# One index copy per gathered unit, lighter first bodies, and attention's first layer as one product of stacked rows

**Trace summary.** How to read it: one execution, slowest core, us unless ns; L and a number is a source line. 1 busy time by engine, 2 the same in 40 slices (tenths; PEclk the granted TensorE clock), 3 DMA queues, 4 the chain that set the end, 5 groups by cost and what they waited for, 6 DMA issues and landing times.

```text
span 1036.3 us, 23781 instructions
## 1 busy us (share of the span) xinstructions
PE 952.3 (92%) x6027; PEld 813.1 (78%) x6027; DVE 724.5 (70%) x2842; ACT 509.5 (49%) x1665; POOL 531.8 (51%) x627
## 2 busy tenths in 40 slices
PE   5699999999999999989999999999989988888886
PEld 3688898989899888877788887788878666666664
DVE  7467567766667666657788888888877666666665
ACT  8255445544545555545655556555655333333332
POOL 4766767676767666766677775677452000000000
PEclk9799889998989999989999999999999999999998
DMA  4511111111111111111111111212145110010010
GB/s 135 181 23 28 25 26 27 26 27 27 29 27 27 27 27 26 27 27 29 34 33 30 33 32 28 43 33 44 30 42 33 29 40 20 20 40 20 21 40 0
DMA packets 104431, 36.73 MB, mean 35 GB/s; under 512 B 92099, under 2 KB 101700, under 8 KB 104388
## 3 DMA queue, kind: packets, MB, share of 16 engines
q1 hardware_dynamic: 87236, 27.42, 10.6%
q0 software_dynamic: 17152, 8.82, 8.3%
HBM read 20.91 MB, written 0.73 MB: 21 GB/s over the span
## 4 chain that ended last, share of the span: by engine, by line
PE 45%; POOL 15%; DVE 15%; issue 11%; DMA 9%; ACT 3%; POOLq 1%; DVEq 0%; SPq 0%; ACTq 0%
PE bank_r L720 15%; POOL fetched L524 15%; DMA fetched<-emb,stage_idx 8%; PE bank_n L720 6%; PE bank_r L713 3%; DVE keep_t L1353 3%; DVE az_t L1349 3%; PE bank L740 3%; PE bank_z L720 3%; PE bank L733 3%; DVE m_t L1327 3%; PE bank_z L713 3%; PE bank L734 2%; PE bank_n L713 2%; DVE bank_n L1329 2%
## 5 line engine op out<-in xcount | busy, mean ns | idle before, releaser
L524 POOL DMA_INDIRECT fetched<-emb,stage_idx x516 | 493.1, 956 | 180.4 <-issue 139.9
L1059 ACT ACTIVATE r_t<-bank_r,bias_col 128x64 f32<-128x64 f32 (+1 forms) x316 | 103.9, 332 | 237.4 <-PE bank_r L720 234.7
L720 PEld LDWEIGHTS bank_r<-keep_t,minus_r 128*128 128x128 f32 x832 | 129.9, 194 | 101.2 <-DVE keep_t L1353 90.2
L720 PE MATMUL bank_r<-keep_t,minus_r 128*128 128x64 f32 (+1 forms) x832 | 175.3, 295 | 33.1 <-DVE keep_t L1353 23.4
L1332 DVE SCALAR_TENSOR_TENSOR m_t<-bank_n,bias_col,r_t 128x64 f32<-128x64 f32 (+1 forms) x322 | 98.4, 308 | 145.9 <-ACT r_t L1059 117.3
L720 PE MATMUL bank_n<-state,gw 128*128 128x64 f32 (+1 forms) x832 | 182.6, 304 | 0.4 <-DVE state L1372 0.2
L720 PE MATMUL bank_r<-v_t,gw 128*128 128x64 f32 (+1 forms) x832 | 171.7, 291 | 1.0 <-DVE v_t L1368 0.2
L720 PE MATMUL bank_z<-state,gw 128*128 128x64 f32 (+1 forms) x832 | 163.9, 281 | 0.0
L720 PEld LDWEIGHTS bank_r<-v_t,gw 128*128 128x128 f32 x832 | 129.1, 197 | 12.7 <-DVE v_t L1365 5.4
L1088 ACT ACTIVATE n_t<-bank_n 128x128 f32<-128x128 f32 (+1 forms) x408 | 102.7, 252 | 69.5 <-DVE bank_n L1339 42.9
L1059 ACT ACTIVATE z_t<-bank_z,bias_col 128x64 f32<-128x64 f32 (+1 forms) x316 | 104.0, 332 | 55.8 <-PE bank_z L720 46.5
(11 more groups left out here) (187 smaller groups left out, 1233.1 us busy)
## 6 DMA issues: line engine op xcount, KB each, us to landing
ring<-state SPq DMA_DIRECT2D x158, 64.0 KB
mult<-att_dram SPq DMA_DIRECT2D x71, 128.0 KB, 3.1
fetched<-emb,stage_idx POOLq DMA_INDIRECT x516, 2.4
ring<-sparse SPq DMA_DIRECT2D x16, 256.0 KB
gw<-gate_w SPq DMA_DIRECT2D x1, 768.0 KB, 5.3
aw<-att_w SPq DMA_DIRECT2D x2, 256.0 KB, 3.6
att_dram<-ring SPq DMA_DIRECT2D x4, 128.0 KB, 2.3
ring<-ints SPq DMA_DIRECT2D x1, 411.0 KB, 3.6
```

The source lines that it names most:

```text
L524: return nc.gpsimd.indirect_dma_start(out=dst, out_offset=None, in_=emb[:, :], in_offset=bass.IndirectOffsetOnAxis(ap=idx, axis=0))
L720: last = mm(to[:, lo:lo + width], w_of(mode), h[:, at:at + width], start=False, stop=True, skip_group_check=True)
L1059: last = A(to[:, at:at + width], x, ACT.Sigmoid, bias=bias(mode, g))
```

**Timings so far.**

| | before |
|---|---|
| time, median of 3 runs | 1039.76 us (1038.65 to 1040.29) |
| profiled execution | 1038.02 us |
| its span | 1036.3 us |
| PE busy | 952.3 us (92%) |
| DVE busy | 724.5 us (70%) |
| ACT busy | 509.5 us (49%) |
| POOL busy | 531.8 us (51%) |
| chain that ended last | PE 45%, POOL 15%, DVE 15%, issue 11%, DMA 9%, ACT 3% |

**Task.**

```python
B, T, E, NF = 256, 200, 32, 2            # D = E * NF = 64
hist_emb = emb[hist_item].reshape(B, T, NF * E)
def step(h, inp):                        # GRU, lengths mask the steps
    r = sigmoid(i_r + h_r)
    z = sigmoid(i_z + h_z)
    n = tanh(i_n + r * h_n)
    h_new = (1.0 - z) * n + z * h
    ...
ai = concatenate([q, keys, q - keys, q * keys], axis=-1)   # keys: the GRU's outputs
h = relu(ai @ w1 + b1)
h = relu(h @ w2 + b2)
s = softmax(mask(h @ w3 + b3))
...
z = av * sigmoid(i_z + h_z)              # AUGRU, av is the score of the step
h_new = (1.0 - z) * h + z * n
```

**Patch.** The x1 units are copied and gathered one at a time, each with a copy of its own indices. In the first body only x1 is gathered; the first two units of group 1 move to a phase of their own, ALONE_SECOND, every later x2 unit moves one body later, and the last one goes to SOFT_1. In the preamble the first turns move ahead of the idle products, of which four are left; several memsets move to an earlier place on VectorE, and the bias parts into body 0. In SOFT_1 and in the phases with an AUGRU the attended keys lie in the lower half only: there VectorE writes query times key into the upper half of a tile, ScalarE copies the keys into its lower half, and one product with a stacked weight replaces the two of layer one, after the seed of the z gate.

```diff
--- before.py
+++ after.py
@@ -74,12 +74,13 @@
 ALONE = Phase((GG,), False, S, 0, S, 0, first=("x1",), second=("x2",))
-ALONE_FIRST = replace(ALONE, att_before=0, second=("x22",))
+ALONE_FIRST = replace(ALONE, att_before=0, second=())
+ALONE_SECOND = replace(ALONE, second=("x22",), name="second")
 ALONE_RESET = replace(ALONE, reset=((1, 0),), second=("x22",))
 ALONE_BOTH = replace(ALONE, name="both")
-ALONE_LAST = replace(ALONE, second=("x2", "x3a"))
+ALONE_LAST = replace(ALONE, second=("x3a", "x2"))
 WIDE_1 = Phase((GG, GG), False, 2 * S, 0, S, 0, first=("x3",), second=("x2",), turns=(3, 5))
-SOFT_1 = Phase((GG, GG), False, 2 * S, 0, 2 * S, 0, first=("x3",), reset=((0, 0),), soft=0)
+SOFT_1 = Phase((GG, GG), False, 2 * S, 0, 2 * S, 0, first=("x3", "x2"), reset=((0, 0),), soft=0)
 MIX_2 = Phase((AG, AG), True, 2 * S, 0, 2 * S, 0, first=("x3",), second=("x22",))
 MIX_2_LAST = replace(MIX_2, second=())
 SOFT_2 = Phase((AG, AG), True, 2 * S, 2, 2 * S, 0, first=("x3", "x4"), reset=((0, 1), (1, 0)), soft=1)
...
@@ -328,14 +332,15 @@
             def loop(phase, low, high):
                 with eng.Fori(0, high - low) as i:
-                    one(phase, eng.snap(limited(low + i, 0, 4 * BODIES)))
+                    one(phase, eng.snap(limited(low + i, 2, 4 * BODIES)))
             one(ALONE_FIRST, 0)
-            loop(ALONE, 1, plan.before)
+            one(ALONE_SECOND, 1)
+            loop(ALONE, 2, plan.before)
             one(ALONE_RESET, plan.before)
             loop(ALONE_BOTH, plan.s2, e[0] - 2)
-            one(ALONE_LAST, eng.snap(e[0] - 2), WIDE_1)
-            one(WIDE_1, eng.snap(e[0] - 1), SOFT_1)
+            one(ALONE_LAST, eng.snap(limited(e[0] - 2, 7, BODIES)), WIDE_1)
+            one(WIDE_1, eng.snap(limited(e[0] - 1, 8, BODIES)), SOFT_1)
             one(SOFT_1, e[0], MIX_2)
             loop(MIX_2, e[0] + 1, e[1] - 1)
             one(MIX_2_LAST, eng.snap(e[1] - 1))
@@ -358,6 +363,11 @@
             return phase.plain and not (phase is SOFT_4 and u < 2)
+
+        def low_pair(phase, u):
+
+
+            return phase.aug or (phase is SOFT_1 and u >= 2)
         def bias(mode, g):
...
@@ -547,16 +557,18 @@
                                stage_idx[:, f, 2 * k + i:2 * k + i + 1]).then_inc(s_pair[f], 16)
             pool.wait_ge(s_table, 1)
-            stage(((0, 1), (1, 1)), 0, 0)
+            stage(((0, 1),), 0, 0)
+            stage(((1, 1),), 0, 4)
             pool.wait_ge(s_stage[0], 1)
             fetch(0)
+            pool.wait_ge(s_stage[1], 1)
             fetch(1)
             pool.wait_ge(s_misc, 1)
             for c in range(2):
                 for f in range(2):
                     gather(target[:, c, f * E:(f + 1) * E], misc_idx[:, c, f:f + 1]).then_inc(s_target, 16)
             pool.wait_ge(s_table, NG)
-            stage(((0, 2), (1, 2)), 0, 8)
+            stage(((0, 2),), 0, 8)
             plan = Plan(pool)
             e = plan.e
@@ -570,13 +582,13 @@
                 out = []
                 for key in sets:
                     if key == "x1":
-                        out += [(((0, body + 2), (1, body + 2)), 0, body * 2 + 2, "x1", body + 1)]
+                        out += [(((f, body + 2),), 0, body * 2 + (2 + f), "x1", body + 1) for f in (0, 1)]
                     if key == "x2":
-                        out += [(((2, body + 1),), 1, body + (1 if phase is ALONE else 2), "x2", body)]
-                    if key == "x22" and phase is ALONE_FIRST:
+                        out += [(((2, body),), 1, body + (0 if phase is ALONE else 1), "x2", body - 1)]
+                    if key == "x22" and phase is ALONE_SECOND:
                         out += [(((2, 1), (3, 1)), 1, 0, "x2", 0)]
                     elif key == "x22" and phase is ALONE_RESET:
-                        out += [(((2, body + 1), (3, 2)), 1, body + 1, "x2", body)]
+                        out += [(((2, body), (3, 2)), 1, body, "x2", body - 1)]
                     elif key == "x22":
                         n = since(pool, plan, phase, body, 0)
                         out += [(((2, body), (3, n + 2)), 1, n * 2 + e[0], "x2", body - 1)]
...
@@ -734,6 +742,14 @@
                 mm(bank_1[:, 0:2 * width], aw1[:, 3, :], qh[:, p % 2, 0:2 * width], start=False,
                    stop=True).then_inc(s_l1, 1)
+            def att_layer1_low(p, width, m, lows):
+
+                pe.wait_ge(s_qh, m)
+                pe.wait_ge(s_a1, m)
+                pe.wait_ge(s_low_h, lows)
+                mm(bank_1[:, 0:2 * width], low_w1[:, :], low_qh[:, p % 2, 0:2 * width], start=True,
+                   stop=True).then_inc(s_l1, 1)
+
             def att_layer2(p, width, m):
                 pe.wait_ge(s_a1, m + 1)
@@ -762,14 +778,14 @@
             keep_busy(14)
             plan = Plan(pe)
             e = plan.e
-            keep_busy(10)
-            pe.wait_ge(s_setup, 1)
             pe.wait_ge(s_permc, 1)
             for f in (0, 1):
                 pe.wait_ge(s_pair[f], 64)
                 last = nc.tensor.transpose(turn_bank[:, f * P:(f + 1) * P],
                                            fetched[:, f, :, :].rearrange("p k d -> p (k d)"), ident[:, :])
             last.then_inc(s_turned["x1"], 1)
+            keep_busy(4)
+            pe.wait_ge(s_setup, 1)
             pe.wait_ge(s_filed["x1"], 2)
             for to, g in ((bank_r, R_), (bank_z[0], Z_), (bank_n[0], N_)):
                 seed(to, ALONE, g, lambda width: ticks(0, 0, 2, width))
...
@@ -790,9 +803,9 @@
             def filed_before(phase, body, n0, n1):
                 if phase in (ALONE, ALONE_RESET):
+                    pe.wait_ge(s_filed["x2"], body * 2)
+                if phase in (ALONE_BOTH, ALONE_LAST, WIDE_1, SOFT_1):
                     pe.wait_ge(s_filed["x2"], body * 2 + 2)
-                if phase in (ALONE_BOTH, ALONE_LAST, WIDE_1, SOFT_1):
-                    pe.wait_ge(s_filed["x2"], body * 2 + 4)
                 if phase is WIDE_1:
                     pe.wait_ge(s_filed["x3"], 2)
                 if phase in (MIX_2, MIX_2_LAST):
...
@@ -843,7 +858,7 @@
                             pe.wait_ge(s_parts, 2)
                         if u == 0 and width:
                             att_layer2(2, width, m - 1)
-                        if width:
+                        if width and not low_pair(phase, u):
                             att_layer1(p, width, m)
                         if u == 0:
                             here = 0 if phase is ALONE_FIRST else slot.copy()
@@ -864,6 +879,8 @@
                             if phase is ALONE_LAST:
                                 pe.wait_ge(s_filed["x3"], 1)
                         seed(bank_z[1 - q], into, Z_, x_of)
+                        if width and low_pair(phase, u):
+                            att_layer1_low(p, width, m, lows * 4 + u // 2)
                         if into.plain:
                             begin_with_bias(bank_n[1 - q], N_, 2)
                     else:
@@ -882,6 +899,10 @@
                         keep_busy(3 * u - 7)
                     if u == 0 and phase is ALONE_FIRST:
                         target_queries()
+                    if u == 1 and phase is ALONE_FIRST:
+                        pe.wait_ge(s_parts, 1)
+                        nc.tensor.transpose(bank_1[:, P:2 * P], part_col[:, :, :].rearrange("p k d -> p (k d)"),
+                                            ident[:, :]).then_inc(s_partt, 1)
                     if u == 0 and phase is WIDE_1:
                         turn_own()
                     if u == phase.turns[0] and phase.first:
...
@@ -1084,8 +1104,15 @@
                         width = phase.att_before if u == 1 else phase.att
                         if width:
                             att_relu1(width, body * 4 + (u // 2 + 1))
+                    width = (phase.att_before if u == 0 else phase.att) if low_pair(phase, u) else 0
+                    if u % 2 == 0 and width:
+                        row = (u + UN - 1) % UN
+                        A(low_qh[D:P, row // 2 % 2, width:2 * width], state[D:P, row, 0:width],
+                          ACT.Copy).then_inc(s_low_h, 1)
                     act.wait_ge(pre_ok, t1)
                     A(n_t[:, 0:w], bank_n[q][:, lo:lo + w], ACT.Tanh).then_inc(n_ok, 1)
+                    if u % 2 and phase.att and (phase.aug or phase is SOFT_1):
+                        A(low_qh[D:P, u // 2 % 2, 0:phase.att], state[D:P, u - 1, 0:phase.att], ACT.Copy)
                     if u == 0 and phase is ALONE_FIRST:
                         target_copies()
                     if u == 1 and phase.att_before:
...
@@ -1197,17 +1231,12 @@
             link(v.tensor_scalar(bias_col[D:P, z:z + 1], bias_col[D:P, z:z + 1], -1.0, None, ALU.mult))
             v.tensor_scalar(half_col[:, :], bias_col[:, :], 0.5, None, ALU.mult)
-            v.tensor_tensor(aw1[:, 1, :], aw1[:, 1, :], aw1[:, 2, :], ALU.subtract)
+            v.memset(low_w1[:, :], 0.0)
```

(74 more changed lines are left out.)

**After the run.** Run time went down by 1.7%.

The changed kernel takes 1021.77 us, median of 4 runs (1020.35 to 1025.2), against 1039.7 us before; the ratio is 0.9834 with a 95% interval of 0.9808 to 0.9859. That is 17.9 us less, where 23 were forecast. The profiled execution took 1021.46 us with a span of 1019.7 us.

A forecast was written before the change was run, and what follows sets the result against it. GpSimd's gathers were taken to bound the first 450 us, where one group advances alone. The terms 13 + 4 + 3 + 3 = 23 us gave a forecast of 1017 us, range 1003 to 1030.

The forecast's parts named there:

- Bound: First 450 us, one group alone: GpSimd's gathers bind; its body falls to some 15 us and the path moves to the recurrence.
- Size of that term: First 450 us: TensorE's waits for gathered data come back, 13 us over 23 bodies, plus 4 us estimated for unrecorded waits.
- Deferred unit: The unit taken out of body 0 returns in a later body with room; no cost was counted.
- Start: Body 0: eight gathers leave and the first turn no longer waits for ten idle products, about 3 us gained.
- Stacked rows: Later stretch of some 300 us: one of two layer-one products goes, in the even step that waits for keep_t; 3 us gained.
- The other way: TensorE as slow as GpSimd in the first stretch, ScalarE copies delay tanh 0.1 us in 110 later steps: 1045 us; slower 0.05.

**Why the prediction was right in sign and range, and where it missed.**

The main cause of the measured gain is the index copy. With two copies in place of one for the pair of x1 units, and nothing else changed, the kernel took 1012.8 us where the kernel before took 1039.02. A pair's copy had to wait until the unit gathered last had landed: 2.51 us from the last gather's issue to its landing, of which GpSimd stood idle 1.78, in a body (eight steps) of 17.27 us. With one copy per unit no copy waits for a landing between 80 and 420 us, and GpSimd waits for TensorE instead (11.9 us in 16 waits). The Trainium skill, in "DMA: Bandwidth & Descriptors", section "Anatomy of one DMA — SWDGE (gpsimd) path", puts a DMA's roughly fixed cost at some 2 us and most of it on the confirmation that the last byte has landed. The trace agrees on the size, with a median of 2.4 us from issue to landing for these gathers; how it divides no run here shows.

Point by point, where "the stage" is the one with a single group, from the first filing of scores to the turn at the start of phase WIDE_1, 182 steps:

- *Bound.* The prediction said that gathers bind the first 450 us and that the recurrence on TensorE would take over. Both held. It put GpSimd's new body at some 15 us by taking off all of the 2.51 us, though the last gather itself holds GpSimd for 0.94 of them; the body came to 15.5 us, still below TensorE's 8 x 2.06 = 16.5.
- *Size of that term.* It was put at 13 us, from the 11.4 us that TensorE's turns waited for data between 100 and 440 us, and 4 us more that no row gave. It came to 27.0 us (401.3 to 374.3 us for the stage), 2.20 to 2.06 us a step. The step that failed is to price the gain by the waits recorded at the turns. The window left out both ends: over the whole stage TensorE's weight loads for the turns waited 17.3 us before, and 1.1 us after. From the waits of before, 64.7 to 466 us (total us, times, longest):

```profile
...
PEld turn_bank L666 <- DMA fetched<-emb,stage_idx: 17.3, 13, 3.0
...
```

  And TensorE ran part of the stage at the lower of its two clock levels, 0.50 (1.2 of 2.4 GHz): the granted clock was 0.86, 0.90 and 0.90 in three of the four 50 us stretches from 100 to 300 us, and 1.00 in all four after. Stretches of before (from and to, length, busy us and count of TensorE, its weight loads, VectorE, ScalarE and GpSimd, then granted clock, DMA share, GB/s): four slow steps, 39 undisturbed ones, and the stage.

```profile
...
124.31:136.27 11.96, 11.96 (x59) 11.96 (x59) 6.07 (x24) 3.73 (x15) 7.79 (x11) 0.51 0.12 21
...
138.58:218.23 79.65, 78.82 (x567) 70.76 (x566) 56.17 (x244) 43.85 (x161) 54.26 (x64) 1.00 0.16 28
64.70:466.00 401.30, 384.40 (x2659) 349.54 (x2658) 263.36 (x1138) 206.01 (x754) 277.13 (x329) 0.94 0.16 27
...
```

  In all, 15 steps in five such stretches, at a granted clock of 0.50 to 0.57 and with no wait at a turn, took 44.1 us, where 2.06 us a step make 30.9. So some 16 us of recorded waits and 13 us of slow steps went; that they sum to more than 27.0 says that not every recorded wait had lengthened the stage. The two trade against each other: with the stacked rows alone the stage took 401.1 us, with 22.0 us of recorded waits and a granted clock of 0.96. TensorE spent part of its slack on running slowly, so the turns' waits understated it. The term to use was the whole stage less TensorE's own pace, and the kernel before shows that pace: the 39 undisturbed steps took 2.04 us each (0.5 us of waits at turns among them). 182 of them are 372 us, 29 less than 401.3. The body of 17.27 us alone would have given some 21 us (0.93 a body over 22.75 bodies): the stage's mean was 17.6 us a body, as GpSimd gathers a fourth unit in some (seven units, in two bodies, took 37.3 us from 252.79 to 290.11).
- *Deferred unit.* The prediction let the unit of group 1 that is put off return "in a later body with room" and put its cost at nothing. That step failed too: it returned in phase SOFT_1, where gathers bind again. There TensorE's turn has to wait for a pair's copy that waits for a landing, then the unit's four gathers of 1.25 us and their landing. The deferral cost 8.6 us (1018.37 us with it and the old preamble, 1009.77 without it and with the new one, which showed no gain by itself), 7.1 of them between the turn at the start of WIDE_1 and the first softmax. The copies alone lengthen that stretch as well, from 31.9 to 34.4 us (438.6 to 473.0); why was not settled.
- *Start.* 3 us were forecast for eight gathers fewer in body 0 and earlier turns, without a row for the figure, and 0 came: the first state was written at 30.5 us in place of 35.9, the first scores filed at 64.9 in place of 64.7. With the new preamble alone on top of copies and stacked rows the time did not move clear of noise (1009.77 us, 1009.65 without; ratios 0.9737 and 0.9722 to the kernel before, with overlapping intervals). And with only two x1 units in turn in body 0, one copy waits for the gathers just issued and the next for TensorE's turn, as GpSimd's timeline of the changed kernel shows:

```profile
...
32.62 0.94 POOL L534 DMA_INDIRECT fetched<-emb,stage_idx  x1 [0.30 <-issue]
36.76 0.18 POOL L549 COPY stage_idx<-table 128x4 uint32<-128x4 uint32 x1 [3.21 <-DMA fetched<-emb,stage_idx]
37.44 0.96 POOL L534 DMA_INDIRECT fetched<-emb,stage_idx  x1 [0.49 <-issue]
...
44.42 0.18 POOL L549 COPY stage_idx<-table 128x4 uint32<-128x4 uint32 x1 [2.27 <-PE turn_bank L678]
...
```

  Body 1's second unit was gathered later than before for that (from 37.44 us, 34.80 before), though less was to be gathered.
- *Stacked rows.* 3 us were forecast; alone they gave 2.6 us (1036.46 against 1039.02 us), and 3.1 us on top of the copies (1009.65 against 1012.8). The reason given, that the even step's chain hardly shortens, fits the rows. TensorE's product, groups by form from 480 to 540 us of the changed kernel, now waits for ScalarE's copy of the keys where a second product had run:

```profile
...
L728 PEld LDWEIGHTS bank_r<-keep_t,minus_r 128*128 128x128 f32 x46 | 7.0, 188 | 4.1 <-DVE keep_t L1389 2.8 <-DVE keep_t L1392 0.4
...
L750 PE MATMUL bank<-low_qh,low_w 128*128 128x256 f32 x22 | 7.6, 428 | 3.2 <-ACT low_qh L1110 3.2
...
```

  The wait for keep_t is still there: 4.1 us, 4.2 before.
- *The other way.* 1045 us were held possible if TensorE was as slow as GpSimd in the first stretch and ScalarE's copies delayed each later tanh. Neither showed: 27.0 us came back in the stage, and with the stacked rows alone the stretch from first to last softmax fell from 301.7 to 299.1 us.

That the forecast gain of 23 us came near the 17.9 measured is in part luck: the first term was 10 us too small, and the start and the deferred unit were together some 12 us too favourable, so the misses nearly cancelled.

The sum of what was measured by parts is -26.2 for the copies, about -3 for the stacked rows, 0 for the preamble and +8.6 for the deferral, -20.6 us; the whole change gave -17.9. The remaining 2.7 us were not settled. In the changed kernel's profile they stand in a stretch where the granted clock was 0.58 (738 to 744 us), and its runs spread over 4.9 us. But the kernel before itself took 1039.7 us beside the whole change and 1036.88 beside the deferral with the old preamble, 2.8 us apart, and against it the two stand at the same ratio, 0.9834 and 0.983.

**What to carry to other kernels.**

Where one engine feeds another and both have slack now and then, price the removal of a wait by the whole stage's time less what the consumer needs for it at its own pace, read where it neither waits nor runs slower, and not by the waits recorded at the hand-over: the consumer may have run slower while it had to wait anyway. A buffer's reuse should wait for work issued at least one full round earlier, and that depends on how many buffers take turns in each stage, the first included. Work that is put off lands somewhere: before counting it as free, look which engine binds in the body that receives it, and what stands ahead of it in that engine's list.

**What the runs showed of the hardware.**

From 100 to 400 us the granted clock fell only in the kernels whose gathers set the pace. In the five kernels with one copy per x1 unit it was 1.00 in every 50 us stretch; in the two with the pair's copy it fell in some of them, and not in the same ones: to 0.86 in 100 to 150 us, 0.90 in 200 to 250 and 0.90 in 250 to 300 before, to 0.90 in 150 to 200 and 0.83 in 250 to 300 with the stacked rows alone. Yet the stage took the same time in these two within 0.2 us (from the first scores to the turn at the start of WIDE_1 401.3 and 466.3 - 65.2 = 401.1 us): while GpSimd's gathers set the pace, the place of the drops did not matter.
